# Later row sums and statistics, other positions of squares and splits, a run-up on TensorE, and 48 half maxima spread as 8, 20 and 20

### What is the reference?

```python
x = L0_attn_x                       # (4, 1024, 128) f32
xn = layernorm(x)
# attention, 16 heads of 8, with a linear position bias
scores = einsum('bhtd,bhsd->bhts', q, k) / sqrt(8) + slopes[:, None, None] * minimum(s - t, 0)
y = softmax(scores) @ v             # then projected: y @ W_proj + b_proj
# experts: top 2 of 8 gates; per expert
inter = xn @ wi.T + bi + (xn @ lora_A[e].T) @ lora_B[e].T
out += gate_e * (relu(inter) @ wo.T + bo)
return x + attention(xn) + experts(xn)
```

### Which lines change?

The maxima's halves move partly to the chunk before, eight of them over two banks. VectorE's row sums of the last group of rows move behind the choice of chunk 2, its statistics and the normalisation behind the output addition; ScalarE's squares of that group move; chunk 1's queries and keys swap banks; TensorE gets four matmuls ahead of its first weights.

```diff
-EARLY_HALVES = {CHUNKS - 2: [0] * 2 + [2] * 11 + [1, 1, 0, 0], CHUNKS - 1: [2] * 12 + [0] * (CT + 1)}
-HALF_BANKS = (1, 2, 5)
+EARLY_HALVES = {CHUNKS - 3: [0] * 4 + [1] * 8 + [0] * 5, CHUNKS - 2: [0] * 2 + [2] * 9 + [1, 1] + [0] * 4,
+                CHUNKS - 1: [2] * 8 + [1] * 4 + [0] * (CT + 1)}
+TWO_BANKED = sum(EARLY_HALVES[CHUNKS - 3])
+HALF_BANKS = (5, 1, 2)
...
+            def run_up(pe):
+
+                pe.wait_ge(s_warm, 1)
+                for _ in range(4):
+                    nc.tensor.matmul(psum[:, 7, :].rearrange("p (n w) -> p n w", n=CT), warm[:, :],
+                                     warm[:, :].unsqueeze(1).to_broadcast([P, CT, P]), start=True, stop=True)
...
+    def first_bank(n):
+        return (2, 5)[n % 2] if n < TWO_BANKED else HALF_BANKS[(n - TWO_BANKED) % RING]
...
-        wait(pe, half_used, n - 2)
-        max_half(pe, 0, v, a, j, h, HALF_BANKS[n % RING])
+        wait(pe, half_used, n - 1 if n < TWO_BANKED else n if n == TWO_BANKED else n - 2)
+        max_half(pe, 0, v, a, j, h, first_bank(n))
...
-    LAST_SPLIT = {(CHUNKS - 2, 6 + 3 * n): (n // 3, n % 3) for n in range(6)}
-    LATE_SQUARES = {(0, 2, 0): range(2 * NT, 2 * NT + 2), (1, 0, 0): range(2 * NT + 12, 2 * NT + 14),
-                    (1, 0, 1): range(2 * NT + 14, TILES)}
+    LAST_SPLIT = {(CHUNKS - 2, 4 + 3 * n): (n // 3, n % 3) for n in range(6)}
+    LATE_SQUARES = {(1, 0): range(2 * NT, 2 * NT + 2), (1, 1): range(2 * NT + 2, 2 * NT + 3),
+                    (1, 2): range(2 * NT + 3, 2 * NT + 5), (1, 4): range(2 * NT + 5, TILES)}
...
-        return FIRST_QK_BANKS[j] if c == 0 else QK_BANKS[j]
+        return FIRST_QK_BANKS[j] if c == 0 else QK_BANKS[1 - j] if c == 1 else QK_BANKS[j]
...
-            if c == 1:
-                pe.wait_ge(qk_copied, 1)
-            elif c >= 2:
+            if c >= 2:
                 pe.wait_ge(vx_copied, (c - 1) * CT + (CT if c == 2 else 3))
             for j, w in enumerate((wq, wk)):
+                if c == 1 and j == 1:
+                    pe.wait_ge(qk_copied, 1)
...
                 if c == 1 and n == 3:
-                    pe.wait_ge(qk_copied, 3)
+                    pe.wait_ge(qk_copied, 4)
...
+        norms.run_up(pe)
         norms.wait_front(pe)
...
-            if c == 0:
-                norms.square(act, 3, range(2 * NT + 2, 2 * NT + 12))
+            if (c, NF) in LATE_SQUARES:
+                norms.square(act, 3, LATE_SQUARES[c, NF])
...
         gate_sum(0, 0)
-        norms.row_sums(dve, 3)
-        norms.means(dve, 3)
         split_qk(0, 0)
...
-            if c + 3 < CHUNKS and c != 1:
-                norm(c + 3, 1 - par)
             if c + 1 < CHUNKS:
                 gate_sum(c + 1, 1 - par)
-            if c == 1:
-                norms.rsqrt(dve, 3)
-                norm(c + 3, 1 - par)
             if c + 2 < CHUNKS:
                 copy_products(c + 2, par)
                 choose(c + 2, par)
+            if c == 0:
+                norms.row_sums(dve, 3)
+                norms.means(dve, 3)
+                split_qk(1, 1)
             if c + 1 < CHUNKS:
                 add_output(dve, c, par)
-            if c == 0:
-                split_qk(1, 1)
+            if c == 1:
+                norms.rsqrt(dve, 3)
+            if c + 3 < CHUNKS:
+                norm(c + 3, 1 - par)
             if c + 3 < CHUNKS:
                 split_qk(c + 2, par)
```

More of the change, by code:

```diff
@@ L157, in build @@
             shifted = tmp("shifted_bits", [P, TILES], I32)
-            warm = tmp("warm", [P, 2])
+            warm = tmp("warm", [P, P])
+            warmed = tmp("warmed", [P, 1])
             GROUPS = (slice(0, CT), slice(CT, NT), slice(NT, 2 * NT), slice(2 * NT, TILES))
@@ L297, in start_vector @@
             def start_vector(dve):
-                nc.vector.memset(warm[:, 0:1], 1.0).then_inc(s_warm, 1)
+                nc.vector.memset(warm[:, :], 1.0).then_inc(s_warm, 1)
                 row_sums(dve, 0)
@@ L308, in start_scalar @@
                 act.wait_ge(s_warm, 1)
-                nc.scalar.activation(warm[:, 1:2], warm[:, 0:1], ACT.Sqrt)
+                nc.scalar.activation(warmed[:, :], warm[:, 0:1], ACT.Sqrt)
                 square(act, 0)
@@ L317, in load_exp @@
                 act.wait_ge(s_root, 3)
-                nc.scalar.activation(warm[:, 1:2], warm[:, 0:1], ACT.Exp)
+                nc.scalar.activation(warmed[:, :], warm[:, 0:1], ACT.Exp)
+            def run_up(pe):
[3 more added lines that the diff above has]
+                                     warm[:, :].unsqueeze(1).to_broadcast([P, CT, P]), start=True, stop=True)
             norms = Steps()
+            norms.run_up = run_up
             norms.load_exp = load_exp
@@ L471, in reduce_half @@
         dve.wait_ge(half_ready, n + 1)
-        nc.vector.tensor_reduce(negmax[:, v, j, a, h:h + 1], psum[:, HALF_BANKS[n % RING], :], AX_X, ALU.max,
+        nc.vector.tensor_reduce(negmax[:, v, j, a, h:h + 1], psum[:, first_bank(n), :], AX_X, ALU.max,
                                 negate=True).then_inc(half_used, 1)
@@ L914, in body @@
                                          bias=bcol[:, BI + f + k:BI + f + k + 1]).then_inc(in1_used, 1)
-                    if (c, f, k) in LATE_SQUARES:
-                        norms.square(act, 3, LATE_SQUARES[c, f, k])
+                    if k == 0 and (c, f) in LATE_SQUARES:
+                        norms.square(act, 3, LATE_SQUARES[c, f])
                 if c == CHUNKS - 1 and f == 2:
@@ L924, in body @@
                     gate(c + 1)
+                    if (c, 1) in LATE_SQUARES:
+                        norms.square(act, 3, LATE_SQUARES[c, 1])
                 elif f == 0:
```

### What did one profiled run look like?

The page is one execution under the profiler, slowest core; times in us unless marked ns, Lnnn a source line. Parts: engine busy times, 40 slices in busy tenths (PEclk is TensorE's granted clock), DMA queues, the critical chain, the costliest instruction groups (busy, mean ns, idle before and its releaser), DMA issues.

```text
span 839.1 us, 24647 instructions
## 1 busy us (share of the span) xinstructions
PE 810.2 (97%) x8492; PEld 361.4 (43%) x8492; DVE 768.1 (92%) x1473; ACT 616.0 (73%) x808; POOL 321.4 (38%) x542
## 2 busy tenths in 40 slices
PE   5888999999999999999999999999999999999998
PEld 3445565444444434434344434344444343444445
DVE  6988785898999999999999999999999999999933
ACT  6663555336788788788888787887888788787884
POOL 1443555343333334333333334334333333343341
PEclk9999999999999999999999999999999999999999
DMA  6238433020111111111111111111111111112002
GB/s 178 66 98 198 112 92 83 2 75 2 42 42 42 43 44 46 56 52 43 45 40 40 40 40 40 40 40 40 40 40 41 41 40 48 53 46 54 3 27 77
DMA packets 42037, 46.02 MB, mean 55 GB/s; under 512 B 7516, under 2 KB 30812, under 8 KB 41992
## 3 DMA queue, kind: packets, MB, share of 16 engines
q1 hardware_dynamic: 41992, 45.43, 19.8%
HBM read 30.33 MB, written 14.68 MB: 54 GB/s over the span
## 4 chain that ended last, share of the span: by engine, by line
PE 91%; DVE 4%; issue 1%; ACT 1%; DMA 1%; SPq 1%; POOL 0%; DVEq 0%; POOLq 0%; ACTq 0%
PE psum L1346 34%; PE psum L450 21%; PE psum L1314 17%; PE psum L800 3%; PE psum L779 3%; PE psum L771 2%; PE psum L765 2%; PE psum L739 1%; PE psum L722 1%; PE psum L1382 1%; DVE res L980 1%; PE psum L1357 1%; SPq L1118 1%; PE psum L528 1%; PE psum L749 1%
## 5 line engine op out<-in xcount | busy, mean ns | idle before, releaser
L487 DVE TENSOR_REDUCE negmax<-psum 128x1 f32<-128x512 f32 x976 | 589.9, 683 | 7.4 <-PE psum L450 7.3
L1456 ACT ACTIVATE probs<-psum 128x1024 f32<-128x1024 f32 x512 | 497.2, 1022 | 120.6 <-PE psum L1314 120.3
L1277 POOL TENSOR_TENSOR probs<-probs,factor 128x256 f32<-128x256 f32 x256 | 187.1, 731 | 382.6 <-ACT probs L1456 382.5
L1346 PE MATMUL psum<-probs,v_stage 128*32 128x256 f32 x4096 | 324.3, 391 | 1.0 <-issue 0.6
L450 PE MATMUL psum<-k_stage,q_stage 63*128 63x128 bf16 (+7 forms) x1792 | 245.2, 289 | 1.6 <-DVE negmax L472 0.6
L1314 PE MATMUL psum<-q_stage,k_stage 63*128 63x128 bf16 (+7 forms) x1792 | 217.2, 287 | 2.4 <-issue 1.4
L450 PEld LDWEIGHTS psum<-k_stage,q_stage 63*128 63x128 bf16 (+1 forms) x1792 | 110.9, 94 | 154.3 <-issue 94.7
L1346 PEld LDWEIGHTS psum<-probs,v_stage 128*32 128x32 f32 x4096 | 82.0, 108 | 117.0 <-issue 109.9
L1314 PEld LDWEIGHTS psum<-q_stage,k_stage 63*128 63x128 bf16 (+1 forms) x1792 | 80.9, 94 | 113.4 <-ACT probs L1456 88.2
L681 POOL TENSOR_TENSOR hid<-relu 128x512 f32<-128x512 f32 x32 | 42.5, 1343 | 72.3 <-ACT relu L921 71.9
L913 ACT ACTIVATE relu<-psum,bcol 128x512 f32<-128x512 f32 x32 | 22.0, 687 | 58.9 <-PE psum L771 58.9
(11 more groups left out here) (99 smaller groups left out, 460.0 us busy)
## 6 DMA issues: line engine op xcount, KB each, us to landing
k_stage<-k_parts SPq DMA_DIRECT2D x64, 192.0 KB
q_parts<-parts SPq DMA_DIRECT2D x48, 128.0 KB, 2.4
k_parts<-parts SPq DMA_DIRECT2D x48, 128.0 KB, 2.4
q_stage<-q_parts SPq DMA_DIRECT2D x64, 96.0 KB
factor<-in_factors SPq DMA_DIRECT2D x32, 128.0 KB, 2.5
k_stage<-in_k_rows SPq DMA_DIRECT2D x64, 48.0 KB
out<-acc SPq DMA_DIRECT2D x8, 256.0 KB, 2.3
q_stage<-in_const_rows SPq DMA_DIRECT2D x64, 6.0 KB
```

Source lines behind the costliest of these rows:

```text
L487: nc.vector.tensor_reduce(negmax[:, slot_of(v), j, a, h:h + 1], psum[:, bank, :], AX_X, ALU.max, negate=True).then_inc(half_used, 1)
L1277: nc.gpsimd.tensor_tensor(tile, tile, factor[:, slot], ALU.mult).then_inc(d_ready, 1)
L1346: ins = nc.tensor.matmul(y_ps[g:g + VP, cols], v_stage[:, slot, i, a, :], probs[:, (2 * i + c) % PROBS, a, cols], start=(i == 0 and begins ...
L1456: nc.scalar.activation(probs[:, n % PROBS], psum[:, bank:bank + 2, :], ACT.Exp).then_inc(e_ready, 1)
```

### How long did it take before?

| | |
|---|---|
| time, median of 3 | 840.66 us (838.75 to 842.42) |
| profiled execution | 840.92 us, span 839.1 us |
| PE busy | 810.2 us (97%) |
| DVE busy | 768.1 us (92%) |
| ACT busy | 616.0 us (73%) |
| PE busy in 21 to 42, 42 to 63, 63 to 84 us | 17.51, 18.12, 17.28 of 21 us |
| PE busy in 84 to 105, 105 to 126, 126 to 147 us | 21.00, 21.00, 21.00 of 21 us |
| DVE busy in 126 to 147, 147 to 168, 168 to 189 us | 12.18, 18.84, 20.32 of 21 us |

### What was predicted before the run?

The prediction took the end of the first phase, paced by TensorE at 19.4 us a chunk, to decide, the second phase being untouched. Gains of 3 + 6 + 1 + 0.5 = 10.5 us gave 830 us, range 826 to 836.

### Did it help?

Change in run time: +0.56%.

The kernel became slower: 845.81 us against 841.44 us (medians of eight runs each), ratio 1.0056 with an interval of 1.0041 to 1.0071. The profiled execution took 844.29 us, with a span of 842.2 us against 839.1 us.

A forecast was written before the change was run, and what follows sets the result against it.

The forecast's parts named there:

- Chunk 0 loses its waits, about 3 us, and the run-up gives 1 more: Chunk 0: TensorE's losses of 1.90 and 1.58 us shrink, about 3 us won; run-up gives 1 to 2, most hidden.
- Chunk 1 wins 6 of its 10.4 us: Chunk 1: 29.8 us, 10.4 over a full chunk; some 4 stay for VectorE's leftovers from chunk 0, 6 us won.
- Chunk 2 on runs at its full pace: First phase after the start: TensorE should set the pace, at 19.4 us a chunk.
- the terms 3, 6 and 1: Start of the first phase: gains of 3 us in chunk 0, 6 in chunk 1 and 1 from the run-up.
- TensorE's sum is the same, since halves only move: End of the first phase: with eight halves gone earlier, TensorE's sum stays the same.
- Chunk 5 may stall about 1 us: Chunk 5: its two banks wait for VectorE's normalisation and split, a possible stall of about 1 us.
- Chunk 6 stalls 1.5 us, so 0 to 1 us is won at the end: Chunk 6: may stall about 1.5 us; 0 to 1 us is won at the end, entered as 0.5.
- The 2.6 us by which the prediction had VectorE limit chunk 6: Chunk 6 before the change: its 24 halves and the late split made VectorE the limit for about 2.6 us.
- The other side: Slower kernel: eleven squares hold ScalarE, late splits hold chunk 5's half maxima; gain and 2 us more lost, 843 us; slower 0.03.

### Why was the prediction wrong?

The prediction was 830 us, 826 to 836, and a faster kernel. It came out at 845.81 us, slower by 0.56%. The main cause is the eight half maxima moved into chunk 5, placed singly behind products of TensorE and ahead of the point where VectorE could take them. With the changed orders and those halves put back into the last two chunks the kernel took 836.65 us, 0.9956 of the time before; in the trace of the change chunk 5 took 26.87 us, and 19.38 us with the halves put back.

- *Chunk 0 loses its waits, about 3 us, and the run-up gives 1 more.* Right in direction and nearly in size: chunk 1's first product came at 41.72 us instead of 44.92. The first eight value matmuls took 2.05 us instead of 3.89.
- *Chunk 1 wins 6 of its 10.4 us.* Mis-sized: it took 25.0 us instead of 29.8, so 4.8 were won. What stayed was a wait of 3.69 us for chunk 3's normalisation. VectorE's four operations for it took 4.72 us where chunk 7's took 1.10; GpSimd was busy nearly all of that time. A granted clock of 0.57 followed, so mostly 1.2 GHz. This differs from execution to execution: of four other traces with the same program up to there, three had a wait of 1.26 us in its place and one of 2.27 us for the copies behind it, one had 3.86 us, and chunk 1 took 24.3 to 26.4 us.
- *Chunk 2 on runs at its full pace.* Missed: chunk 2 took 21.5 us, not 19.4 (20.2 to 23.1 in those four). The statistics, a normalisation and a split now lay in it, VectorE came late to the copies, and TensorE waited 1.96 us for them at 84.14 us. The start of the kernel thus gave 5.8 us, where the terms 3, 6 and 1 add up to 10.
- *TensorE's sum is the same, since halves only move.* This step failed. A half costs TensorE by the slot, that is, by the place behind a product, whether one half or a pair stands there: a product with one half behind it repeats after 1.38 us, with two also after 1.38, without after 0.86. The 48 halves had 25 slots and got 31, as twelve more of them go singly, in chunks 5 and 7; six slots at 0.52 us are 3.1 us by estimate. With only the halves moved, and no wait, chunk 5 grew by 3.6 us, 0.45 for each of its eight slots, and the kernel took 843.98 us, 3.0 more than before. For the same reason chunk 7 hardly shrank (18.35 us against 18.48) although four halves left it: it kept its twelve slots.
- *Chunk 5 may stall about 1 us.* This step failed too: TensorE's wait for the third half was 2.24 us, and 7.49 - 3.6 - 2.24 = 1.65 us is left, mainly the low clock behind it, with a product of 1.12 us taking 2.04. The prediction saw that normalisation and split stood ahead, but took the split at its quiet length. Pushed back by 1.1 us of normalisation it ran into GpSimd's additions. With that normalisation alone put back ahead, the wait was 0.62 us, the clock stayed up in chunk 5, which took 23.65 us, and the kernel took 840.07 us. With the halves as pairs in later slots the wait was 0.21 us and the kernel took 838.22 us.
- *Chunk 6 stalls 1.5 us, so 0 to 1 us is won at the end.* Its four halves less were worth 0.4 us (23.30 us against 23.73, with only the halves moved). In the change it took 24.29 us: a granted clock of 0.89, 0.50 and 0.76 from 164 to 170 us, which none of four other traces with the same halves in chunk 6 shows (23.29 or 23.30 us in each), goes with the 1.0 us more. (The 2.6 us by which the prediction had VectorE limit chunk 6 stand in none of its rows; in the chain of waits before, VectorE has 1.65 and 1.21 us there.) The end lost: from chunk 5's start to the second phase's first output matmul 69.5 us passed instead of 61.6.
- *The other side.* The way named as the strongest, late splits that hold chunk 5's halves until stalls eat the gain, at 843 us, happened in part: a late split did hold them, but wait and low clock make 3.9 of chunk 5's 7.5 us, and the slots, which it doesn't name, the other 3.6. Its part about ScalarE's eleven squares was not tested by itself.

The chunks add up to the profile's loss: 5.8 us won, 7.5 lost in chunk 5, 0.6 in chunk 6 and 0.1 won in chunk 7 make 2.1 us at the start of the second phase. The profiled span is 3.1 us longer; the last 1.0 us lies in the second phase, and its cause stays open. The medians differ by 4.4 us. The profiled execution, 844.29 us, lies at the low end of this kernel's eight, which go from 843.59 us at a mean granted clock of 0.996 to 848.47 us at 0.989; more low clock in the others would fit, but no trace of them shows it.

### What carries over to other kernels?

Work squeezed between an engine's products has a price by the gap it opens, so find out from neighbouring rows what one, two and no inserted pieces cost before spreading them; splitting pairs can double the bill. Room in an engine's busy share is not enough to take work early: what counts is when, in its program order, the consumer comes to the first piece, since a producer that runs in order stops all work behind it. Two edits that are each understood alone can collide: here the new orders were worth -4.3 us and the moved halves +3.0, and both together +4.4.

### What did the runs show of the hardware?

Two halves put between TensorE's products cost the time of one: pair and single both make a slot of 1.38 - 0.86 = 0.52 us. Chunk 7 took 18.48 us with twelve pairs and 18.35 with eight pairs and four singles. The two of a pair read different partitions, the first from 0 on and the second from 64 on. The Trainium skill, TensorE: Matmul & The Clock Gate, in "Part 3: Packing small matmuls — row/col tiling", says that small matmuls in different row groups of the array run at the same time; the trace agrees, with 0.39 us from start to end for one matmul of 51x512 as for two.

VectorE's split steps took 1.38 us instead of 0.43 (the cast) and 1.64 instead of 0.69 (the subtraction) while GpSimd added. The Trainium skill, SBUF — State Buffer, in "Who interferes with whom", says that a VectorE instruction in a two-port mode, which a cast can enter, is blocked for a whole instruction if GpSimd came first, and that one with two SBUF inputs contends with GpSimd's reads; the lengthened steps, 0.95 us each, are in line with it. With chunk 7's normalisation put back, the same cast began ahead of GpSimd's first addition (130.09 against 130.27 us) and took 0.43 us; no run here took the additions away.

A wait of 2.24 us by TensorE was followed by some four microseconds at a granted clock of 0.56 to 0.59, so mostly at 1.2 GHz; waits of 0.62 and 0.21 us at about the same place left it at 1.00. But the length of a wait didn't settle it alone. In chunk 6 of the change a wait of 0.60 us was followed by a clock down to 0.50, and with only the halves moved the same wait, with the same busy time of TensorE around it (1.27 of 2 us against 1.26), left it at 1.00. In chunk 1 a wait of 2.27 us was followed by a clock down to 0.50 with the new orders alone, and by 1.00 throughout with chunk 7's normalisation put back, which is the same program up to there.
